# A transformer layer on graphs, eight cores: the first rounded affine maps and the first query products in halves of 256 tokens

**Trace summary.** One profiled execution on the slowest core, in us unless ns is written; L12 is line 12 of the kernel. 1 busy time (PEld: TensorE's weight loads), 2 busy tenths in 40 slices (PEclk: granted clock), 3 DMA queues, 4 the chain that ended last, 5 costly groups with the idle time before them and its releaser, 6 DMA issues.

```text
span 312.0 us, 5077 instructions; the slowest of 8 cores (292.7 to 312.0 us)
## 1 busy us (share of the span) xinstructions
PE 299.0 (96%) x1724; PEld 247.3 (79%) x1724; DVE 159.0 (51%) x220; ACT 143.4 (46%) x217; POOL 133.8 (43%) x106
## 2 busy tenths in 40 slices
PE   1699999999999999999999999999999999999995
PEld 0588888888888788887888888888888888888884
DVE  3787658653504987646953534415234344242453
ACT  1456911444362157468654535446445364353410
POOL 2282851074142140645539381384545835653000
PEclk9998888888888888888888899999999999999999
DMA  7997000400004000000010400401204004010024
GB/s 144 309 261 241 1 0 2 137 0 0 3 0 103 3 2 0 2 0 1 2 67 1 134 2 0 134 2 38 97 0 137 2 2 134 0 67 2 1 95 174
DMA packets 6216, 17.96 MB, mean 58 GB/s; under 512 B 816, under 2 KB 1200, under 8 KB 5808
## 3 DMA queue, kind: packets, MB, share of 16 engines
q1 hardware_dynamic: 6048, 17.63, 19.2%
q10 hardware_dynamic: 144, 0.02, 0.0%
HBM read 15.55 MB, written 2.10 MB: 57 GB/s over the span
## 4 chain that ended last, share of the span: by engine, by line
PE 95%; DMA 2%; issue 1%; DVE 0%; SPq 0%; ACT 0%; POOL 0%; DVEq 0%; ACTq 0%; POOLq 0%
PE lin L87 10%; PE lin L89 9%; PE lin L88 9%; PE ps_out L87 5%; PE ps_r L88 5%; PE ps_r L87 5%; PE ps_r L89 5%; PE ps_out L88 5%; PE ps_out L89 5%; PE ps_x L87 5%; PE ps_x L88 5%; PE ps_x L89 5%; PE lin L1053 3%; PE ps_z L87 3%; PE ps_z L89 3%; PE ps_z L88 3%
## 5 line engine op out<-in xcount | busy, mean ns | idle before, releaser
L846 DVE TENSOR_TENSOR x<-ps_r,x 128x512 f32<-128x512 f32 x30 | 20.7, 692 | 56.8 <-PE ps_r L89 56.8
L836 DVE TENSOR_TENSOR h_lo<-h_lo_raw,h_hi 128x512 fp32r<-128x512 f32 x32 | 23.9, 753 | 13.7 <-ACT h_hi L592 13.6
L570 ACT ACTIVATE snaps<-ps_x 128x512 f32<-128x512 f32 x21 | 12.6, 599 | 39.6 <-PE ps_x L89 39.6
L403 POOL TENSOR_TENSOR w_lo<-w_lo_raw,w_hi 128x1024 fp32r<-128x1024 f32 x7 | 16.8, 2399 | 31.7 <-ACT w_hi L541 31.7
L330 POOL TENSOR_TENSOR rstd<-var_eps,minus_half 128x1 f32<-128x1 f32 (+1 forms) x13 | 8.4, 650 | 42.8 <-DVE var_eps L805 34.4
L408 POOL TENSOR_TENSOR w_lo<-w_lo_raw,w_hi 128x1024 fp32r<-128x1024 f32 x8 | 19.1, 2391 | 17.6 <-ACT w_hi L545 17.6
L585 ACT ACTIVATE h_lo_raw<-h_lo_raw,cols 128x512 f32<-128x512 f32 x21 | 15.2, 724 | 23.5 <-DVE h_lo_raw L831 23.5
L87 PE MATMUL ps_out<-w_hi,h_lo 128*128 128x512 f32 x64 | 25.4, 397 | 0.2 <-DVE h_lo L836 0.2
L88 PE MATMUL ps_out<-w_lo,h_hi 128*128 128x512 f32 x64 | 25.3, 396 | 0.0
L89 PE MATMUL ps_out<-w_hi,h_hi 128*128 128x512 f32 x64 | 25.3, 396 | 0.0
L88 PE MATMUL ps_r<-w_lo,h_hi 128*128 128x512 f32 x60 | 23.8, 396 | 0.0
(11 more groups left out here) (179 smaller groups left out, 792.8 us busy)
## 6 DMA issues: line engine op xcount, KB each, us to landing
w_lo_raw<-in_w SPq DMA_DIRECT2D x16, 512.0 KB, 3.9
x<-in_x SPq DMA_DIRECT2D x8, 256.0 KB, 8.8
out<-x SPq DMA_DIRECT2D x7, 256.0 KB, 2.1
wk_lo_raw<-in_wqkvo SPq DMA_DIRECT2D x1, 1024.0 KB, 12.1
wv_lo_raw<-in_wqkvo SPq DMA_DIRECT2D x1, 1024.0 KB, 14.0
wo_lo_raw<-in_wqkvo SPq DMA_DIRECT2D x1, 1024.0 KB, 18.2
wq_lo_raw<-in_wqkvo SPq DMA_DIRECT2D x1, 768.0 KB, 10.0
wq_lo_raw<-in_wqkvo SPq DMA_DIRECT2D x1, 256.0 KB, 8.6
```

Source lines behind the costliest of these rows:

```text
L403: pool.tensor_tensor(w1_lo[n % 2][:, 4:8], w1_raw[n % 2][:, 4:8], w1_hi[n % 2][:, 4:8].bitcast(F32), ALU.subtract).then_inc(w1s_split, 1)
L570: act.activation(snaps[:, j], ps_x[:, :], ACT.Copy).then_inc(snap_done[j], 1)
L836: dve.tensor_tensor(lo, raw, hi.bitcast(F32), ALU.subtract).then_inc(h_split[c], 1)
L846: dve.tensor_tensor(x[:, tile], acc_bank(n, tile), x[:, tile], ALU.add).then_inc(acc_added, 1)
```

**Old kernel.**

| what | before |
|---|---|
| time, median of 3 runs | 313.58 us (313.53 to 313.63) |
| profiled execution: its time; span of the slowest core (2) | 313.31 us; 312.0 us |
| spans of all cores | 292.7 to 312.0 us |
| TensorE busy on core 2 | 299.0 us, 96% |
| VectorE, ScalarE, GpSimd busy | 159.0, 143.4, 133.8 us |
| chain that ended last | TensorE 95%, DMA 2%, issue 1% |
| PE granted clock, core 2, at 17.90 to 22 us; 22 to 60; 60 to 200; 200 to 312 | 1.00; 0.81; 0.84; 0.99 |
| first products of 512 columns on core 2, start to start | 0.43 us at 14.17 to 17.16 us, 0.22 to 0.23 us from 18.13 us |

**Computes.**

```python
nx = _layernorm(x, ln1_g, ln1_b)
q = (nx @ Wq + bq).reshape(B, S, HEADS, HEAD_DIM)
k = (nx @ Wk + bk).reshape(B, S, HEADS, HEAD_DIM)
v = (nx @ Wv + bv).reshape(B, S, HEADS, HEAD_DIM)
scores = jnp.einsum('bqhd,bkhd->bhqk', q, k) / np.sqrt(HEAD_DIM)
scores = jnp.where(adj_mask[:, None, :, :], scores, NEG)
attn = jax.nn.softmax(scores, axis=-1)
out = jnp.einsum('bhqk,bkhd->bqhd', attn, v).reshape(B, S, H)
x = x + (out @ Wo + bo)
nx = _layernorm(x, ln2_g, ln2_b)
mlp = jax.nn.gelu(nx @ W1 + b1, approximate=False) @ W2 + b2
return x + mlp
```

**Patch.** Each of the four rounded maps of the first group is made in two halves of 256 tokens, the first when two of the four tiles are transposed. TensorE transposes the other two tiles only after the first halves have been read from the banks. The unrounded and low parts of chunk 0 are made in halves too. In `first_queries` chunk 0 is taken in two halves of 256 tokens, and in the first the products of `w_hi` with `nxT_hi` come ahead of those with `w_lo`. Chunks 1 to 3 are multiplied as before, at the full width of 512 tokens.

```diff
+HALF = GT // 2
...
+            def first_hi(half, k):
+                tokens = slice(half * HALF, (half + 1) * HALF)
+                act.wait_ge(t_done, KC * half + k + 1)
+                act.activation(nxT_hi[0][:, k, tokens], first_t[k][:, tokens], ACT.Identity, scale=ln1_g[:, k:k + 1],
+                               bias=ln1_b[:, k:k + 1]).then_inc(nx_hi_done, 1)
...
             act.wait_ge(cols_loaded, 16)
+            first_hi(0, 0)
+            first_hi(0, 1)
+            first_hi(0, 2)
+            first_hi(0, 3)
             wq_hi_of(0)
-            affine(0, 0, nxT_hi, nx_hi_done)
-            affine(0, 1, nxT_hi, nx_hi_done)
+            first_hi(1, 0)
+            first_hi(1, 1)
             wq_hi_of(1)
-            affine(0, 2, nxT_hi, nx_hi_done)
+            first_hi(1, 2)
+            first_hi(1, 3)
             affine(0, 2, nxT_raw, nx_done)
             wq_hi_of(2)
             wq_hi_of(3)
-            affine(0, 3, nxT_hi, nx_hi_done)
             affine(0, 3, nxT_raw, nx_done)
...
             ln_eps(3, 4)
+            nx_raw(0, 0)
             ln_norm(2)
             ln_norm(3)
+            nx_lo(0, 0, 0)
             wq_lo_of(0)
-            dve.wait_ge(cols_loaded, 16)
-            nx_raw(0)
-            nx_lo(0, 0)
+            nx_raw(0, 1)
+            nx_lo(0, 0, 1)
             nx_raw(1)
             nx_lo(0, 1)
...
-                for c in range(KC):
+                for c, half in [(0, 0), (0, 1)] + [(c, None) for c in range(1, KC)]:
                     last = c == KC - 1
+                    tokens = slice(0, GT) if half is None else slice(half * HALF, (half + 1) * HALF)
+                    pe.wait_ge(nx_hi_done, (KC if half != 0 else 0) + c + 1)
+                    if half == 0:
+                        pe.wait_ge(w_hi_done[0], 1)
+                        for m in range(KC):
+                            pe.matmul(lin[bank_of("U", 0, 3 * m)][:, tokens], w_hi[0][:, c, m * P:(m + 1) * P],
+                                      nxT_hi[0][:, c, tokens], start=True, stop=False, skip_group_check=True)
                     pe.wait_ge(wq_split[c], 1)
-                    pe.wait_ge(nx_hi_done, c + 1)
                     for blocks in [[m] for m in range(KC)] if last else [range(KC)]:
                         for m in blocks:
-                            for w in (w_lo, w_hi):
-                                pe.matmul(lin[bank_of("U", 0, 3 * m)], w[0][:, c, m * P:(m + 1) * P], nxT_hi[0][:, c, :],
-                                          start=c == 0 and w is w_lo, stop=False, skip_group_check=True)
-                        pe.wait_ge(nx_split, c + 1)
+                            for w in (w_lo,) if half == 0 else (w_lo, w_hi):
+                                pe.matmul(lin[bank_of("U", 0, 3 * m)][:, tokens], w[0][:, c, m * P:(m + 1) * P],
+                                          nxT_hi[0][:, c, tokens], start=False, stop=False, skip_group_check=True)
+                        pe.wait_ge(nx_split, c + (half != 0) + 1)
...
-            def token_transposes(g):
-                for t in range(TILES):
+            def token_transposes(g, tiles):
+                if g == 0 and tiles[0] > 0:
+                    pe.wait_ge(nx_hi_done, KC)
+                    pe.wait_ge(nx_raw_done, 1)
+                for t in tiles:
                     pe.wait_ge(zn_done[0], TILES * g + t + 1)
                     for k in range(KC):
                         mm = pe.transpose(first_t[k][:, t * P:(t + 1) * P], z1[g][:, t, k * P:(k + 1) * P], ident[:, :])
-                        if t == TILES - 1:
+                        if t == tiles[-1]:
                             mm.then_inc(t_done, 1)
...
             pe.wait_ge(ident_done, 1)
-            token_transposes(0)
+            token_transposes(0, range(2))
+            token_transposes(0, range(2, TILES))
             first_queries()
```

More of the change, by code:

```diff
@@ L490, in weight_hi @@
                 act.activation(w_hi[i][:, :, :], w_raw[i][:, :, :], ACT.Copy).then_inc(w_hi_done[i], 1)
+            def first_hi(half, k):
[3 more added lines that the diff above has]
+                               bias=ln1_b[:, k:k + 1]).then_inc(nx_hi_done, 1)
             def affine(g, k, out, done):
-                act.wait_ge(t_done, KC * g + k + 1)
+                act.wait_ge(t_done, KC * (g + 1) + k + 1)
                 act.activation(out[g][:, k], first_t[k], ACT.Identity, scale=ln1_g[:, k:k + 1],
@@ L730, in ln_norm, with nx_raw @@
                                   ALU.subtract, ALU.mult).then_inc(zn_done[0], 1)
-            def nx_raw(k):
-                dve.wait_ge(nx_hi_done, k + 1)
-                dve.tensor_scalar(nxT_raw[0][:, k], first_t[k], ln1_g[:, k:k + 1], ln1_b[:, k:k + 1],
+            def nx_raw(k, half=None):
+                tokens = slice(0, GT) if half is None else slice(half * HALF, (half + 1) * HALF)
+                if half == 0:
+                    dve.wait_ge(cols_loaded, 16)
+                dve.wait_ge(nx_hi_done, (KC if half != 0 else 0) + k + 1)
+                dve.tensor_scalar(nxT_raw[0][:, k, tokens], first_t[k][:, tokens], ln1_g[:, k:k + 1], ln1_b[:, k:k + 1],
                                   ALU.mult, ALU.add).then_inc(nx_raw_done, 1)
@@ L745, in weight_lo, with nx_lo @@
                                   ALU.subtract).then_inc(w_split[i], 1)
-            def nx_lo(g, k):
-                dve.wait_ge(nx_hi_done, KC * g + k + 1)
+            def nx_lo(g, k, half=None):
+                tokens = slice(0, GT) if half is None else slice(half * HALF, (half + 1) * HALF)
+                dve.wait_ge(nx_hi_done, (KC * (g + 1) if half != 0 else 0) + k + 1)
                 if g == 0 and k < RAW_DVE:
-                    dve.wait_ge(nx_raw_done, k + 1)
+                    dve.wait_ge(nx_raw_done, k + (half != 0) + 1)
                 else:
                     dve.wait_ge(nx_done, KC * g + k + 1 - RAW_DVE)
-                dve.tensor_tensor(nxT_lo[g][:, k], nxT_raw[g][:, k], nxT_hi[g][:, k].bitcast(F32),
+                dve.tensor_tensor(nxT_lo[g][:, k, tokens], nxT_raw[g][:, k, tokens], nxT_hi[g][:, k, tokens].bitcast(F32),
                                   ALU.subtract).then_inc(nx_split, 1)
@@ L1034, in unit @@
                     if j == 0:
-                        pe.wait_ge(nx_split, KC * g + c + 1)
+                        pe.wait_ge(nx_split, KC * g + c + 2)
                     nx = (nxT_hi[g][:, c, :], nxT_lo[g][:, c, :])
@@ L1044, in first_queries @@
             def first_queries():
-                for c in range(KC):
+                for c, half in [(0, 0), (0, 1)] + [(c, None) for c in range(1, KC)]:
                     last = c == KC - 1
+                    tokens = slice(0, GT) if half is None else slice(half * HALF, (half + 1) * HALF)
+                    pe.wait_ge(nx_hi_done, (KC if half != 0 else 0) + c + 1)
+                    if half == 0:
+                        pe.wait_ge(w_hi_done[0], 1)
+                        for m in range(KC):
+                            pe.matmul(lin[bank_of("U", 0, 3 * m)][:, tokens], w_hi[0][:, c, m * P:(m + 1) * P],
+                                      nxT_hi[0][:, c, tokens], start=True, stop=False, skip_group_check=True)
                     pe.wait_ge(wq_split[c], 1)
-                    pe.wait_ge(nx_hi_done, c + 1)
                     for blocks in [[m] for m in range(KC)] if last else [range(KC)]:
                         for m in blocks:
-                            for w in (w_lo, w_hi):
-                                pe.matmul(lin[bank_of("U", 0, 3 * m)], w[0][:, c, m * P:(m + 1) * P], nxT_hi[0][:, c, :],
-                                          start=c == 0 and w is w_lo, stop=False, skip_group_check=True)
-                        pe.wait_ge(nx_split, c + 1)
+                            for w in (w_lo,) if half == 0 else (w_lo, w_hi):
+                                pe.matmul(lin[bank_of("U", 0, 3 * m)][:, tokens], w[0][:, c, m * P:(m + 1) * P],
+                                          nxT_hi[0][:, c, tokens], start=False, stop=False, skip_group_check=True)
+                        pe.wait_ge(nx_split, c + (half != 0) + 1)
                         for m in blocks:
-                            mm = pe.matmul(lin[bank_of("U", 0, 3 * m)], w_hi[0][:, c, m * P:(m + 1) * P], nxT_lo[0][:, c, :],
-                                           start=False, stop=last, skip_group_check=True)
+                            mm = pe.matmul(lin[bank_of("U", 0, 3 * m)][:, tokens], w_hi[0][:, c, m * P:(m + 1) * P],
+                                           nxT_lo[0][:, c, tokens], start=False, stop=last, skip_group_check=True)
                         if last:
@@ L1246, in _ @@
                 elif kind == "T":
-                    token_transposes(g)
+                    token_transposes(g, range(TILES))
                 elif kind == "S":
```

**Effect.** The edit hardly moved the run time (-0.27%).

| what | before | after |
|---|---|---|
| time, median of 15 runs each | 313.53 us | 312.71 us |
| ratio, with its 95% interval | | 0.9973 (0.9962 to 0.9984) |
| the same pair measured again, 15 and 10 runs | 313.37 us | 312.72 us |
| its ratio | | 0.9979 (0.9966 to 0.9991) |
| profiled execution: its time, span of the slowest core | 313.31 us, 312.0 us | 312.31 us, 310.8 us |

The change makes the kernel faster by 0.82 us, 0.27%. In the executions compared here the granted clock of TensorE fell to 0.81 on the core that set the time; cores on which it stayed at 1.00 end near 292 us in both kernels, and the ratios leave out slower executions, among them one of 333.63 us before and one of 332.58 us in the repeat after.

What follows compares the result with a forecast made beforehand. TensorE was taken to bound the kernel. Gap and unhidden weight load, 0.6 + 0.1 = 0.7 us, of which all or about 0.35 us would stay, gave 313.58 - 0.65 = 312.9 us, range 312.1 to 313.7.

Steps and rivals of the forecast that it cites:

- TensorE bounds the kernel, and the change acts on its first product: Whole kernel: TensorE busy 299.0 of 312.0 us, waiting for almost nothing after its first product, which the change brings forward.
- The first halves are mapped in idle time, and the second transposes come no later: Between the two pairs of tiles: first halves mapped while TensorE and ScalarE idle; VectorE's map falls into its rstd wait.
- 0.6 us of gap and 0.1 us of unhidden weight load: Between transposes and first products: products follow at 13.0 us instead of 13.60, plus the unhidden load, 0.7 us gained.
- Half products cost nothing extra: First products: 256 columns cost 0.21 us, half of 0.43; opposite case 0.33 us each, 24 times, about 314.4 us.
- All 0.7 us stay if the rise of the clock comes along, half if not: TensorE's rise to 2.4 GHz, by 18.13 us: if earlier with the work, 0.7 us stay; if unmoved, about 0.35 us.
- the sum by the gap: At the first product: 0.6 us of gap plus 0.1 us from the unhidden weight load, 0.7 us together.
- Nothing later waits for more than 0.2 us, so only the gain at the start counts: After the start: no later wait on ScalarE or VectorE exceeds 0.2 us, so the gain should reach the end.
- What the start gains is gained in time: At the kernel's end: the start's gain comes off the time in full, 313.58 - 0.65 = 312.9 us.

**Why the prediction was right, and where a step of it failed.**

The main cause: TensorE, busy for 96% of the span, gets its first product 0.71 us sooner after the transposes (1.61 us after the third tile's first transpose instead of 2.32), and keeps most of it to the end. Over the cores on which the granted clock fell to 0.81, the mean span went from 311.60 to 310.69 us, 0.91 us less. About 0.27 us of this is something else: one activation of ScalarE near 145 us started that much late before the change, and no longer does. The kernel before with four tiny activations added to ScalarE's stream, and nothing else, shows this alone (on cores at the full clock the activation waits 0.73 to 0.75 us for its operand instead of 0.99 and 1.01). The start is left with 0.64 us. About 0.2 us are lost again outside the spans: an execution takes 1.5 us more than the span of its slowest core, where it took 1.3. Measured time: 313.53 to 312.71 us, for a forecast of 312.9; over the executions of the repeat the mean fell by 0.74 us.

- *TensorE bounds the kernel, and the change acts on its first product.* Right. On the six cores that can be laid side by side the mean lead is 0.77 us at 30 us and, without ScalarE's 0.27, 0.65 us at 300 us.
- *The first halves are mapped in idle time, and the second transposes come no later.* Right. The half maps ran from 8.80 to 10.8 us, and the transposes began at 11.25 us, waiting for the norm as before. With the maps in halves alone and the products at full width, the product came 0.21 us sooner and the cores' spans fell by 0.55 us, 0.27 of it ScalarE's delay.
- *0.6 us of gap and 0.1 us of unhidden weight load.* The sum was right and its second term wrong. The product moved up by 0.71 us against the transposes, all of it gap, and the first four half products still took 1.00 us (12.91 to 13.91), 0.15 more than the next four (0.85).
- *Half products cost nothing extra.* Right at the lower level, 0.85 us for four or 0.21 each. At 2.4 GHz they step by 0.12 us where half of a full product's 0.226 is 0.113: for the twelve that ran there 0.06 us.
- *All 0.7 us stay if the rise of the clock comes along, half if not.* The rise did more than come along. Read from where the products begin to follow each other faster, it came at 16.6 us on average of the cores before the change (15.0 to 19.2), and at 15.0 and 15.4 us in two profiles after it, while the first product moved from 13.9 to 13.0 and 13.1 us. With the first product held at 14.2 and 14.3 us, filling the gap ahead of it moved the rise 1.6 us and the first key product 0.5 us forward. But the granted clock then fell to 0.81 sooner too, at 19.6 and 20.2 us on average of the cores instead of 21.2. On core 2 it was 19 instead of 22 us, and 3 us at 0.81 instead of 1.00 cost 0.57 us there; the rise came 2.1 us sooner for a product 0.7 us sooner, and half of the difference, 0.7 us, is an estimate of what that gave. The two nearly cancel, so that the sum by the gap came out, in part by luck. The forecast had the rise and not the fall.
- *Nothing later waits for more than 0.2 us, so only the gain at the start counts.* This step failed. The 0.2 us wait for VectorE near 145 us was itself no part of the kernel's work: it went away and took 0.27 us with it. The start itself gave 0.64 us where 0.65 was forecast; the rest of the 0.91 us is this term.
- *What the start gains is gained in time.* This was taken for granted and missed by 0.2 us. The time above the slowest core's span was 1.25 to 1.36 us in all 56 executions of the kernel before and of the one with four small activations, and 1.48 to 1.58 us in all 51 of the changed kernel, of the one with its first product held and of the one with the maps alone in halves, which has no more matmuls than the kernel before. So neither the activations nor the matmuls bring it; what does is open. This loss and ScalarE's 0.27 us nearly cancel, and that the forecast of the time came so close is luck to this extent.
- *What the forecast left out altogether* is how much more than 0.8 us hangs on the first microseconds. With the first product held until 13.9 us instead of 13.1 on the same chip, four of five executions kept a granted clock of 1.00 and took 294.5 us, where before and after the change it fell to 0.81 in every execution and they took 313.4 and 312.7 us. The forecast took the fall as given. For this change that was true, as it fell in both kernels.

The Trainium skill, "TensorE: Matmul & The Clock Gate", section "Wait — 56ns, not 53.3ns?", has 426.7 ns from one matmul of 512 columns to the next at 1.2 GHz and 215.7 ns at 2.4 GHz. The traces agree at the lower level (0.43 us) and show more at the upper (0.226 us).

**What to carry to other kernels.**

Where the bounding engine starts late, look at what its first instruction needs of each operand and bring that part alone: here half of one map, and the rounded part of the weight ahead of the low part. Splitting the producers without the consumer gave 0.28 us of 0.64. In a comparison of some tenths of a microsecond, lay the two traces side by side to the end, as a step that no line of the diff explains can be a third of the gain. Compare the time with the slowest span too: here 0.2 us of what the spans gained did not reach it. And on eight cores look at the granted clock before anything else: a wait that seems a loss can keep it up, and idle time filled for a sooner rise can bring it down.

**What the runs showed of the hardware.**

- How TensorE starts bears on whether the granted clock falls to 0.81. Count the executions in which the slowest core had a mean clock of 0.90 (to two digits) or less. On a first chip, where the changed kernel was not run: kernel before 4 of 29; with four small activations 4 of 12; first product held, with a gap of 0.7 us ahead of it, none of 12; the gap filled with transposes 6 of 12; the pause between the tiles filled 6 of 6. On a second chip: before 15 of 15, changed 10 of 10, maps alone in halves 8 of 8, first product held 1 of 5. At stake are 18 us.
- Of what in the start decides it, the profiles point to the time of the rise to 2.4 GHz. Cores fell in pairs (0 and 1, 2 and 3, and so on). Take the five profiles of the kernel before, the changed kernel (two), the one with the maps alone in halves and the one with the first product held, on the second chip. In the 14 pairs that fell the earlier of the two rises came at 16.4 us or before, in the 6 that did not at 17.5 us or later. The gap ahead of the first product does not sort them so: with the maps alone in halves it was 0.17 us on both cores 4 and 5, which stayed at 1.00, and on cores 0 to 3, which fell. On the first chip a pair stayed at 1.00 with rises at 16.9 and 14.7 us. No run moved the rise alone, so the cause is open.
- The fall lasted 159 to 164 us on every core that fell in the five profiles with one, whether it began at 17 or at 28 us: on core 2 from 22 to 183 us before the change and from 19 to 183 us after it, with TensorE busy throughout and for 127 us after. In the kernel with the maps alone in halves cores 6 and 7 ended at 310.5 and 311.3 us (mean clock 0.903), and cores 4 and 5 of the same die at 292.1 and 292.3 us (0.999 and 1.000).
- The Trainium skill, "TensorE: Matmul & The Clock Gate", section "Seeing it yourself", tells of a peak-current limiter that takes a whole die to 13/16 once three of its cores run dense matmuls and holds it while the load lasts. The traces agree on the level, 0.81. They differ on the rest: two cores of a die fell while two did not, and the clock came back under load.
- An activation of ScalarE started 0.27 to 0.28 us late where a packet of instructions (queue q14) followed it 0.64 to 0.95 us later, and on time when four more activations ahead of it had moved that packet to 6 or 7 us ahead of it. That the fetch of code delays it would fit, though not a wait for this packet, which comes after the delay; it was not tested apart from the shift.
- The time above the slowest core's span was 2.6 to 3.1 us in all six executions with the pause between the tiles filled by nine transposes, and 1.3 us in the kernel before. No trace shows what fills it.
